# Experts 9, 10 and 14 fetched before the expert tiles, the shared weights split after the late norm, and five token tiles summed on TensorE

**Profiler page.** The page is one execution under the profiler, slowest core; times in us unless marked ns, Lnnn a source line. Parts: engine busy times, 40 slices in busy tenths (PEclk is TensorE's granted clock), DMA queues, the critical chain, the costliest instruction groups (busy, mean ns, idle before and its releaser), DMA issues. The chain is left out here.

```text
span 1128.7 us, 19427 instructions
## 1 busy us (share of the span) xinstructions
PE 1004.3 (89%) x6616; PEld 887.4 (79%) x6616; DVE 816.9 (72%) x1703; ACT 707.1 (63%) x1380; POOL 442.7 (39%) x489
## 2 busy tenths in 40 slices
PE   1789979899799989999999999999999887696996
PEld 1678868688588778888888989888898786586995
DVE  6687774877632369788888978888898887653764
ACT  3477756776552468777787777778787663143661
POOL 5164431644157813342404342251414525632441
PEclk9889989999999999999999999999999896988999
DMA  4100000000311202948322834040211386285435
GB/s 134 33 1 1 1 5 1 1 1 1 117 31 41 74 24 84 260 144 222 99 79 71 235 78 150 1 132 10 88 54 47 100 301 236 91 273 199 128 111 210
DMA packets 78256, 109.22 MB, mean 97 GB/s; under 512 B 16496, under 2 KB 62704, under 8 KB 75600
## 3 DMA queue, kind: packets, MB, share of 16 engines
q1 hardware_dynamic: 72064, 76.37, 22.8%
q0 software_dynamic: 6096, 31.61, 7.5%
HBM read 57.27 MB, written 50.68 MB: 96 GB/s over the span
## 5 line engine op out<-in xcount | busy, mean ns | idle before, releaser
L347 PE MATMUL PS<-R 128*128 128x512 f32 (+3 forms) x2669 | 575.9, 360 | 47.9 <-DMA R<-split 9.7
L347 PEld LDWEIGHTS PS<-R 128*128 128x128 f32 x2669 | 429.9, 196 | 105.0 <-issue 26.8
L1747 DVE TENSOR_TENSOR R<-PS,R 128x512 fp32r<-128x512 f32 x320 | 205.1, 682 | 40.3 <-ACT R L1408 39.4
L1408 ACT ACTIVATE R<-PS 128x512 fp32r<-128x512 f32 x320 | 174.9, 596 | 80.8 <-PE PS L846 79.7
L1371 ACT ACTIVATE FA<-PS,nmax 128x1024 f32<-128x1024 f32 (+1 forms) x160 | 192.6, 1204 | 35.9 <-DVE nmax L1736 19.3
L859 PE MATMUL PS<-R 128*128 128x256 f32 x1408 | 203.4, 290 | 12.1 <-DVE FB L1755 10.8
L846 PE MATMUL PS<-eye,FA 128*128 128x128 f32 x1408 | 186.5, 277 | 12.7 <-DVE R L1747 4.4
L846 PEld LDWEIGHTS PS<-eye,FA 128*128 128x128 f32 x1408 | 161.9, 142 | 45.2 <-issue 20.5
L859 PEld LDWEIGHTS PS<-R 128*128 128x128 f32 x1408 | 179.6, 191 | 20.3 <-issue 17.4
L1736 DVE TENSOR_REDUCE nmax<-PS 128x1 f32<-128x1024 f32 x128 | 155.5, 1220 | 32.6 <-PE PS L347 22.1
L535 POOL TENSOR_SCALAR R<-R 64x512 fp32r<-64x512 f32 x40 | 25.8, 645 | 225.5 <-ACT R L1523 164.7
(11 more groups left out here) (270 smaller groups left out, 1314.7 us busy)
## 6 DMA issues: line engine op xcount, KB each, us to landing
R<-split POOLq DMA_DIRECT2D x16, 1280.0 KB, 8.6
rows<-FA SPq DMA_DIRECT2D x3, 5869.5 KB, 25.2
split<-R SPq DMA_DIRECT2D x32, 512.0 KB, 3.3
FA<-rows SPq DMA_DIRECT2D x47, 136.5 KB, 2.2
wst<-w_in SPq DMA_DIRECT2D x4, 1024.0 KB, 5.1
FB<-we_in SPq DMA_DIRECT2D x16, 256.0 KB, 4.0
split<-R SPq DMA_DIRECT2D x16, 256.0 KB, 2.5
FB<-k_in SPq DMA_DIRECT2D x16, 128.0 KB, 2.0
```

Source lines behind the costliest of these rows:

```text
L347: last = mm(out, a, b, start=(n == 0), stop=(n == len(passes) - 1), skip_group_check=skip)
L1408: a_(L.pt[0][:, (u // 2) % 2, 4 * g_:4 * g_ + 4, (u % 2) * P:(u % 2) * P + P], L.turn(u, g_).rearrange("p (t n) -> p t n", t=4), ACT.Copy) ...
L1747: inc(v.tensor_tensor(lo, turned, hi.bitcast(F32), ALU.subtract), "p_lo")
```

**Starting point.**

| what | value |
|---|---|
| median of three runs | 1132.3 us |
| profiled execution, its own time | 1130.53 us |
| its span | 1128.7 us |
| mean granted clock of TensorE | 0.964 |
| TensorE busy (matmuls) | 1004.3 us, 89% of the span |
| VectorE busy | 816.9 us, 72% |
| ScalarE busy | 707.1 us, 63% |
| GpSimd busy | 442.7 us, 39% |

**Task.**

```
# last stage, n = 1024 tokens, E = 16 experts, I = 192, top 4 of 2 groups of 4
h = layernorm(x)
tidx, tw = route(h)                    # 4 experts per token and their weights
y = sum over the token's 4 experts: (silu(h @ w1[e].T) * (h @ w3[e].T)) * tw @ w2[e].T
shared = (silu(h @ ws1.T) * (h @ ws3.T)) @ ws2.T
x = x + tanh(g) * (y + shared)
```

**Modification.**

- GpSimd fetches experts 0 to 2 and waits for the late norm of the first half before it splits the shared expert's weights; before, it split them first.
- Expert 14 is fetched ahead of all scatters; before, ahead of the result scatter of tile 10.
- Experts 9 and 10 are fetched within the second half's row scatters, ahead of the last six (index 26 of 0 to 31), behind a wait for the shared expert's last product. Expert 11 is fetched when row tile 3 has come in, expert 12 at tile 3, expert 15 at tile 8 as before. The groups are now (9, 10), (11, 14), (15), and expert 12 counts on the first group's semaphore.
- TensorE runs 56 filler matmuls instead of 24 before the first tile.
- TensorE sums token tiles 1, 3, 5, 6 and 7. ScalarE makes 20 diagonal matrices instead of 12, the last eight in buffers of the first eight, once TensorE is done with them. VectorE's and the stores' order is 0, 2, 1, 4, 3, 5, 6, 7.

```
-PE_SUMS = (1, 3, 5)
+PE_SUMS = (1, 3, 5, 6, 7)
+SUM_ORDER = (0, 2, 1, 4, 3, 5, 6, 7)
+SUM_BANKS = (0, 1, 2, 3, 5)
+FETCH_AT = 26
-FETCHED = ((0, 1, 2), (3, 4, 5), (6, 7, 8, 13), (9, 10), (11, 12), (14, 15))
+FETCHED = ((0, 1, 2), (3, 4, 5), (6, 7, 8, 13), (9, 10), (11, 14), (15,))
+FETCHED_IN[12] = 0
...
+        pool.wait_ge(s["pj_done"], 28 * NG1)
+        for e in range(3):
+            fetch_expert(e)
+        pool.wait_ge(s["ln_xn"], 4 * NB + 1)
+        pool.sem_inc(s["pool_free"], 1)
         for r in range(2):
             pool.wait_ge(s["raw_in"], 80 * E + 32)
             split(*ew[r], raw_in[r]).then_inc(s["ew_split"], 1)
             pool.wait_ge(s["ew_split"], r + 1)
-        pool.wait_ge(s["pj_done"], 28 * NG1)
-        for e in range(3):
-            fetch_expert(e)
...
                 for k in range(4):
                     i = 4 * t + k
+                    if i == FETCH_AT:
+                        pool.wait_ge(s["e_y"], 4)
+                        for e in (9, 10):
+                            fetch_expert(e)
                     g.indirect_dma_start(rows_d, bass.IndirectOffsetOnAxis(ap=slots[:, i:i + 1], axis=0), row_tiles[t],
                                          None).then_inc(s[f"placed_rows{c}"], 16)
+        pool.wait_ge(s["wo_done"], 4 + 4 * NG1)
+        fetch_expert(14)
         pool.wait_ge(s["filled"], 48)
         place_rows(0)
         place_rows(1)
...
-        pool.wait_ge(s["e_y"], 4)
         pool.wait_ge(s["got3"], 16)
-        fetch_expert(9)
+        fetch_expert(11)
         for j in range(TILES):
             r = j % RINGS
-            if j in (2, 4, 6):
-                fetch_expert(9 + j // 2)
+            if j == 3:
+                fetch_expert(12)
             if j == 8:
                 pool.wait_ge(s["y_done"], 8)
                 fetch_expert(15)
-            if j == 10:
-                pool.wait_ge(s["wo_done"], 4 + 4 * NG1)
-                fetch_expert(14)
...
         pe.wait_ge(s["e_full"], 4)
-        for n in range(24):
+        for n in range(56):
             busy(2 + n % 2)
...
-        pe.wait_ge(s["diag_set"], 12)
         for i, t in enumerate(PE_SUMS):
             pe.wait_ge(s[f"got{t}"], 16 * len(range(t, TILES, HELD)) + 16)
+            pe.wait_ge(s["diag_set"], 4 * i + 4)
             for k in range(4):
-                last = mm(PS[:, i, 0:256], diag[4 * i + k], back[t][:, D * k:D * k + D], start=(k == 0), stop=(k == 3))
+                last = mm(PS[:, SUM_BANKS[i], 0:256], diag[(4 * i + k) % 12], back[t][:, D * k:D * k + D], start=(k == 0), stop=(k == 3))
```

More of the change, by code:

```diff
@@ L494, in _ @@
             sp.dma_start(back[t], parts[t]).then_inc(s[f"got{t}"], 16)
-        for t in range(NB * TT):
-            sp.wait_ge(s["out_ready"], t + 1)
+        for n, t in enumerate(SUM_ORDER):
+            sp.wait_ge(s["out_ready"], n + 1)
             sp.dma_start(out_d[t // TT, (t % TT) * P:(t % TT) * P + P, :], x[:, t, :]).then_inc(s["stores"], 16)
@@ L747, in _ @@
         pool.sem_inc(s["consts"], 1)
[L749 to L752, removed]
         def fetch_expert(e):
@@ L761, in _ @@
             fetch_expert(e)
+        pool.wait_ge(s["ln_xn"], 4 * NB + 1)
+        pool.sem_inc(s["pool_free"], 1)
+        for r in range(2):
+            pool.wait_ge(s["raw_in"], 80 * E + 32)
+            split(*ew[r], raw_in[r]).then_inc(s["ew_split"], 1)
+            pool.wait_ge(s["ew_split"], r + 1)
         pool.wait_ge(s["scored"], UNITS * (2 * NG1 + 2))
@@ L1291, in tile_gate_up @@
                 group_of = FETCHED_IN[j]
-                pe.wait_ge(s[f"weights_in{group_of}"], 16 * len(FETCHED[group_of]))
+                pe.wait_ge(s[f"weights_in{group_of}"], 16 * (len(FETCHED[group_of]) + (j == 12)))
             if j < 2:
@@ L1641, in share_matrix @@
                 act.wait_ge(s["weighted"], 1)
-                act.wait_ge(s["y_done"], 16)
             c = 4 * PE_SUMS[i // 4] + i % 4
-            a_(diag[i], eye[:, :], ACT.Copy, scale=weight[:, c:c + 1]).then_inc(s["diag_set"], 1)
+            a_(diag[i % 12], eye[:, :], ACT.Copy, scale=weight[:, c:c + 1]).then_inc(s["diag_set"], 1)
         rows_hi(0)
@@ L1658, in _ @@
                 share_matrix(j - 28)
+        for i in range(12, 4 * len(PE_SUMS)):
+            act.wait_ge(s["part_sum"], i // 4 - 2)
+            share_matrix(i)
     @block.vector
@@ L2280, in _ @@
         dve.wait_ge(s["weighted"], 1)
-        for t in range(NT):
+        for t in SUM_ORDER:
             if t in PE_SUMS:
@@ L2284, in _ @@
                 dve.wait_ge(s["part_sum"], i + 1)
-                inc(v.tensor_tensor(x[:, t, :], PS[:, i, 0:256], x[:, t, :], ALU.add), "out_ready")
+                inc(v.tensor_tensor(x[:, t, :], PS[:, SUM_BANKS[i], 0:256], x[:, t, :], ALU.add), "out_ready")
                 continue
```

**Predicted.** After the last row scatter TensorE was taken to set the pace over 47 expert tiles, except at weight waits. The terms -11.5 + 0.3 - 2.3 + 2 - 0.7 + 0 = -12.2 us gave 1120.0 us, range 1114 to 1127 us.

**Outcome.** The edit saved 1.3% of the run time.

The changed kernel took 1118.07 us, the median of four runs (1116.62 to 1119.57), against 1132.64 us before (four runs, 1128.62 to 1135.87). The ratio is 0.9873 with a 95% interval of 0.9839 to 0.9908. The profiled execution took 1117.71 us, with a span of 1115.9 us; the span before was 1128.7 us, so 12.8 us are to be found between the two traces.

A forecast was written before the change was run, and what follows sets the result against it.

The forecast's parts named there:

- That both stalls go: In the expert tiles, TensorE's two weight waits of 5.09 and 4.61 us should go, as experts 11 and 12 have no backlog.
- What the stalls cost: In the expert tiles, both stalls with about 1 us of slow clock after each: about 11.5 us gained.
- Expert 15: In the expert tiles, its weights still have only about 7 us to land; 0.3 us lost was allowed.
- The norm: At the late norm, four operations take about 1.7 us instead of 4.28 us without GpSimd's split beside them: 2.3 us gained.
- The fetches ahead of the last six scatters: At the second half's row scatters, two fetches stand ahead and the last row lands near 988 us: 2 us lost.
- The strongest way to a slower kernel: Fetches take 6.5 us or more, scatters land 10 us late and expert 15 stalls TensorE: about 1134 us.
- The filler: Before the first tile, 32 further filler matmuls may keep the clock up for the first tiles: 0.7 us gained on average.
- The tail, the sums of the last token tiles: At the kernel's end, TensorE needs 2.01 us per token tile, up to about 1126.3 us: nothing gained.

**Why the prediction was right, and where its terms were off.**

The forecast was 1120.0 us, from a sum of -12.2 us; the kernel took 1118.07 us, inside the range of 1114 to 1127 us.

**The main cause of the gain is the two stalls of TensorE that are gone.** In the kernel before, the tile stream stopped for 5.09 us and 4.61 us because the weights of experts 12 and 14 had not landed. In the kernel after it doesn't stop, and from tile 3 to the last product it takes 93.71 us instead of 107.57 us: 13.86 us less. With the fetches of experts 9 to 12 put back the first stall returned (4.86 us idle, 8.0 us in the stream, 1122.02 us); with that of expert 14 put back the second one did (6.93 us idle, 9.3 us, 1127.23 us); and with all these fetch moves alone, on the kernel before, TensorE waited for no fetch and the kernel took 1123.36 us against 1133.45 us.

- **That both stalls go: right, but the reason given for the first is a part of it.** The forecast said that experts 11 and 12 would have no backlog of fetches before them. Before, three fetches went out some 4 us apart beside the tiles' own traffic, and the third, expert 12's, landed 9.1 us after its issue; it now takes 6.7 us. The change does two more things at this place: expert 12 goes out three tiles earlier, some 6.2 us, and it no longer shares a semaphore with expert 11. With the old fetches and the old pair put back, expert 11 had landed about 1 us before TensorE stopped, and tile 11 stood until expert 12 was there too. By an estimate from these times the pair made one tile, 2.08 us, of the 4.86 us idle. How much the new pairs alone would have gained is open, as no run changes them by themselves. At the second stall the pair made no difference, as expert 15, which shares the semaphore with expert 14, had gone out 11.1 us ahead of it.
- **What the stalls cost: too small.** The forecast added about 1 us of slow clock to each stall and came to 11.5 us; it was 13.86 us. This is the term that was mis-sized. The forecast read only the first six matmuls behind the stall (2.27 us). After 4.6 to 5.1 us idle the transposes (0.63 us a pair instead of 0.38 us) and part of the next tile (2.21 us for eleven matmuls instead of 1.89 us) were slow too. Over those 2.27 us for six the granted clock was 0.51, the lower of the two levels (1.2 of 2.4 GHz); its mean from 1020 to 1036 us was 0.71. The rest behind the idle time was 1.85 and 2.3 us in the kernel before, and 3.1 us with the fetches of 9 to 12 put back.
- **Expert 15: not even the 0.3 us allowed.** No wait for it is in the trace. The forecast gave it about 7 us to land. It went out at 1014.77 us and landed in 6.8 us, and its tile's products begin at about 1023.0 us, so it had 8.3 us, 1.4 us more than it needed.
- **The norm: right, 2.3 us forecast.** Its four operations took 1.37 us instead of 4.28 us (forecast: about 1.7 us), and the stretch from the norm to the shared expert's last product became 2.23 us shorter. With the split put back in front they took 4.44 us, and the kernel 1120.17 us. The Trainium skill, "SBUF — State Buffer", section "SBUF: two separate sides", says that VectorE in a two-port mode and GpSimd hold one shared port pair in turn, each for a whole instruction; the trace agrees. In the kernel before, the three operations that met the split lasted 1.11, 1.01 and 2.00 us, and each ended 0.1 to 0.2 us behind the end of one of GpSimd's instructions (of 1.82, 0.84 and 1.83 us). The fourth, behind the split, lasted 0.40 us, as all four do in the kernel after.
- **The fetches ahead of the last six scatters: right, 2 us forecast.** The last scatter landed 5.13 us after its issue instead of 2.68 us, 2.45 us later. With experts 9 to 12 fetched at their old places it landed in 2.64 us. From the filler's start to tile 0 it took 18.84 us instead of 16.14 us, 2.70 us more, and 0.62 us of that came back up to tile 3. So what the norm gave was used up here, and tile 3 began at 997.24 us in both kernels. The strongest way to a slower kernel, scatters 10 us late, did not come.
- **The filler: wrong, no gain is shown where 0.7 us was forecast.** The forecast had the longer filler keep the clock up for the first tiles. TensorE was still idle for 3.75 us before the first tile, and tile 0 ran at the low clock (2.28 us for its six matmuls, the same as before). With 24 filler matmuls in place of 56 it took 2.29 us. The 0.62 us between tile 0 and tile 3 look like the forecast, but with 24 put back that stretch was 5.92 us, shorter than the 6.19 us with 56.
- **The tail, the sums of the last token tiles: 0.5 us gained where none was forecast.** From the landing of tile 5's rows to VectorE's last sum it took 5.95 us instead of 6.41 us. The six kernels with five sums on TensorE show 5.94 or 5.95 us, the two with three sums 6.40 and 6.41 us. TensorE does the last three token tiles in 5.46 us, close to three times 2.01 us, as the forecast had it. The end of the span gave this back, as the last store was waited for 2.9 us instead of 1.4 us; two of the eight kernels show the longer wait, and nothing ties it to the change.

Part of the agreement of the total is luck: the stalls cost 2.4 us more than forecast and expert 15 0.3 us less, while the filler brought 0.7 us less and the end of the span, with the last store, 1.1 us less. The medians fell by 14.6 us and the two profiled spans by 12.8 us; the executions spread over 7.3 us before and 3.0 us after, so the 1.8 us between the two figures stay unexplained.

**What to carry to other kernels.**

Cost a stall of TensorE by the distance between the same products with and without it, or to where the stream is back in step, and not by its idle time: here 5.09 us idle were 6.94 us. Look for the place where the least urgent traffic is beside a bulk transfer: here two 1280 KB fetches put off the first tile by 2.6 to 3.4 us (18.75 to 19.53 us in five kernels, against 16.14 us) when they stood ahead of six scatters, and by 6.4 us (22.54 against 16.14 us) beside the first row read. When one semaphore stands for two transfers, the first user waits for the later one: here tile 11 stood for weights that only tile 12 uses. Two late fetches in a row are not two independent losses, since the first stall gives the second fetch time (8.0 and 9.3 us alone, 13.86 us together); test them one at a time and together.

**What the runs showed of the hardware.**

- Transfers on GpSimd's queue that follow two 1280 KB fetches land later: the last scatter took 5.13 to 6.11 us in the five kernels that have the fetches six scatters ahead of it, and 2.64 to 2.84 us in the three that don't.
- A 136.5 KB read on SyncE's queue took 8.54 us while those fetches ran, and 2.25 to 2.60 us in the seven other kernels. Moving the fetches off the scatters moved their cost there and made it larger: from the filler's start to tile 0 it took 16.14 us without the fetches, 18.75 to 19.53 us with them among the scatters and 22.54 us with them behind.
- 12.88 us of filler followed by 3.75 us idle left TensorE at the low clock for the first tile: the granted clock was 1.00 over the filler and 0.50 over the tile's transposes and its six matmuls. In the kernel with experts 9 to 12 fetched late only 1.40 us were idle, and the first transposes ran at the full clock (0.44 us a pair instead of 0.69 us, granted clock 1.00), but the next six matmuls took 2.09 us, at a granted clock of 0.56.
- VectorE's four norm operations lasted 1.11, 1.01, 2.00 and 0.40 us where the first three met GpSimd's split, and 0.40 to 0.41 us each where none did.
